# Minus the maximum from SBUF by four one-row matmuls, and a ring of six PSUM banks split into four and two

### Which function is being tuned?

```python
x = x + 0.5 * ffn(layernorm(x))
x = x + attn(layernorm(x))
x = x + 0.5 * ffn(layernorm(x))
# attn, for each of 2 batches and 4 key/value heads (8 passes):
scores = einsum('bkgqd,bkpd->bkgqp', rope(q), rope(k)) * D ** -0.5
probs = softmax(where(causal, scores, -1e30))
out = einsum('bkgqp,bkpd->bkgqd', probs, v)
```

### Which lines change?

- The diagonal matrix of a tile is used once: a new step `MINUS` multiplies it by ones into a bank, and ScalarE copies the 128 x 512 result to SBUF (`minus_max`, four slots).
- A new step `ADD` at the head of each group of four blocks opens the four banks with one matmul each: one row of ones and one row of `minus_max`, on partitions 0, 32, 64 and 96. `ST` then only adds its two matmuls.
- `ST` has four banks of its own, one for each block of the group. All other steps take two banks in turn.
- Rough scores are begun earlier (8 blocks and not 4 ahead of the tile's length), and those of four tiles, not three, belong to the end of the pass before.
- ScalarE copies the attention output straight into `attnT`, which VectorE then scales in place.

```diff
+SIDE = 2
-DIAG_SLOTS = 4
+MINUS_SLOTS = 4
-S_AHEAD = 3
+S_AHEAD = 4
...
             for u in range(S_AHEAD, tiles):
-                a = self.start[u] - u - 4
+                a = self.start[u] - u - 8
                 scores(u, max(a, 0), max(a + u, 2.5))
+                timed.append((max(self.start[u] - 6.5, 5.5), ("MINUS", u)))
...
+                if n > 0:
+                    self.steps.append(("ADD", g))
                 for i in range(n):
                     self.steps.append(("ST", GROUP * g + i))
...
+        self.side = RING if which == "first" else SIDE
+        others = [s for s in self.ring if s[0] != "ST"]
+        self.places = others + [None] * (-len(others) % self.side)
...
     def bank(self, s):
 
-        return self.place[s] % RING
+        if s[0] == "ST":
+            return s[1] % GROUP
+        return RING - self.side + self.place[s] % self.side
...
+                    elif s[0] == "MINUS":
+                        act.wait_ge(ring_ready, count("ring", plan.ready_no[s]))
+                        nc.scalar.copy(minus_max[:, s[1] % MINUS_SLOTS, :], ring_bank[plan.bank(s)][:, :]).then_inc(ring_emptied["act"], 1)
...
                 def take_ring_bank(s):
 
+                    if s[0] == "ST":
+                        pe.wait_ge(ring_emptied["exp"], count("exp", s[1] - GROUP + 1))
+                        return ring_bank[plan.bank(s)]
...
+                    elif s[0] == "MINUS":
+                        u = s[1]
+                        pe.wait_ge(diag_ready, count("diag", 0 if plan.blocks and u == S_AHEAD - 1 else plan.diag_no[u] + 1))
+                        nc.tensor.matmul(take_ring_bank(s)[:, :], ones_r[:, :], diag[:, :, :], start=True, stop=True).then_inc(ring_ready, 1)
+                    elif s[0] == "ADD":
...
+                        opened = [take_ring_bank(st) for st in these]
+                        for r, st in enumerate(these):
+                            row = slice(32 * r, 32 * r + 1)
+                            nc.tensor.matmul(opened[r][:, :], ones_r[row, :], minus_max[row, plan.blocks[st[1]][0] % MINUS_SLOTS, :],
+                                             start=True, stop=False)
                     elif s[0] == "ST":
 
                         i = s[1]
                         u, j = plan.blocks[i]
-                        if j == 0:
-                            pe.wait_ge(diag_ready, count("diag", plan.diag_no[u] + 1 if u >= S_AHEAD else u + 1 - S_AHEAD))
-                        sb_ = take_ring_bank(s)[:, :]
-                        nc.tensor.matmul(sb_, ones_r[:, :], diag[:, u % DIAG_SLOTS, :, :], start=True, stop=False)
+                        sb_ = ring_bank[plan.bank(s)][:, :]
```

More of the change, by code:

```diff
@@ L101, in __init__ @@
                 scores(u, 22 + u, 22.9 + u)
+                if u < S_AHEAD - 1:
+                    timed.append((24.1 + u, ("MINUS", u)))
             timed.sort(key=lambda x: x[0])
@@ L104, in __init__ @@
         else:
+            timed.append((1.5, ("MINUS", S_AHEAD - 1)))
             for t in range(AHEAD, tiles):
-                a = self.start[t] - t - 4
+                a = self.start[t] - t - 8
                 tile(t, max(a - 12, 0), max(a - 7.5, 2.5), max(a - 3.5, 5))
             for u in range(S_AHEAD, tiles):
-                a = self.start[u] - u - 4
+                a = self.start[u] - u - 8
                 scores(u, max(a, 0), max(a + u, 2.5))
+                timed.append((max(self.start[u] - 6.5, 5.5), ("MINUS", u)))
             for u in range(tiles):
@@ L114, in __init__ @@
                 if u < tiles - 1:
-                    timed.append((GROUP * (g + 3) + 1.5, ("Y", u)))
+                    timed.append((GROUP * (g + 3 if u >= 5 else g + 2) + 1.5, ("Y", u)))
             if which == "body":
@@ L121, in __init__ @@
                 for u in range(S_AHEAD):
-                    scores(u, *[(end - 7, end - 5), (end - 3.5, end - 1.5), (end + 5, end + 6)][u])
+                    if u < S_AHEAD - 1:
+                        scores(u, end - 9.5 + 2.2 * u, end - 8 + 2.2 * u)
+                        timed.append((end - 6.6 + 2.2 * u, ("MINUS", u)))
+                    else:
+                        scores(u, end + 5, end + 6)
             timed.sort(key=lambda x: x[0])
@@ L130, in __init__ @@
                 n = min(GROUP, end - GROUP * g)
+                done = 0
+                if n > 0:
+                    self.steps.append(("ADD", g))
                 for i in range(n):
@@ L134, in __init__ @@
                         self.steps.append(("ACC", GROUP * g + i - 2))
-                    self.steps += mine[len(mine) * i // n:len(mine) * (i + 1) // n]
+                    put = len(mine) * (i + 1) // n
+                    self.steps += mine[done:put]
+                    done = max(done, put)
                 if n <= 0:
@@ L161, in __init__ @@
         self.tile_no = {t: i for i, t in enumerate(projected)}
-        self.ring = [s for s in self.steps if s[0] in ("PROJ", "S", "Q", "K", "ST", "SUM", "Y")]
+        self.ring = [s for s in self.steps if s[0] in ("PROJ", "S", "Q", "K", "ST", "SUM", "Y", "MINUS")]
         self.ready_no = {s: i + 1 for i, s in enumerate(self.ring)}
-        self.places = self.ring + [None] * (-len(self.ring) % RING)
+        self.side = RING if which == "first" else SIDE
+        others = [s for s in self.ring if s[0] != "ST"]
+        self.places = others + [None] * (-len(others) % self.side)
+        for s in self.steps:
+            if s[0] == "MINUS" and self.blocks and s[1] != S_AHEAD - 1:
+                old = (s[1] - MINUS_SLOTS) % tiles
+                assert self.steps.index(s) > self.steps.index(("ADD", (self.start[old + 1] - 1) // GROUP))
         self.place = {s: i for i, s in enumerate(self.places) if s}
@@ L167, in __init__ @@
         for s in self.ring:
-            engine = "exp" if s[0] == "ST" else "act" if s[0] in ("PROJ", "Q", "K") else "dve"
+            engine = "exp" if s[0] == "ST" else "act" if s[0] in ("PROJ", "Q", "K", "MINUS") else "dve"
             count[engine] += 1
@@ L190, in occupant @@
     def occupant(self, e):
-        back = e - RING
+        back = e - SIDE
         while self.places[back] is None:
-            back -= RING
+            back -= SIDE
         engine, n = self.emptied[self.places[back]]
@@ L286, in macaron_block @@
         xn_first = sb("xn_first", [P, GT, D], F32)
-        diag = sb("diag", [P, DIAG_SLOTS, G, P], F32R)
+        diag = sb("diag", [P, G, P], F32R)
+        minus_max = sb("minus_max", [P, MINUS_SLOTS, G * P], F32R)
         rope_a = sb("rope_a", [P, RC], F32)
@@ L291, in macaron_block @@
         stage = sb("stage", [P, STAGE_SLOTS, G + 2, P], F32R)
-        attnT = sb("attnT", [P, 2, PAIRS * P], F32)
         recipT = sb("recipT", [P, PAIRS * P], F32)
@@ L299, in macaron_block @@
         chunk_max = sb("chunk_max", [P, 2, G, 4], F32)
-        attn_raw = sb("attn_raw", [P, 2, PAIRS * P], F32)
+        attnT = sb("attnT", [P, 2, PAIRS * P], F32)
         recip8 = sb("recip8", [P, 8], F32)
-        neg_max = sb("neg_max", [P, DIAG_SLOTS, G], F32)
+        neg_max = sb("neg_max", [P, G], F32)
         ident_r = sb("ident_r", [P, P], F32R)
@@ L609, in attention @@
                         act.wait_ge(pv_done, count("block", plan.start[u + 1]))
-                        act.wait_ge(attn_ready, count("unit", u - 1))
-                        nc.scalar.copy(attn_raw[:, u % 2, :], attn_bank[u % 2][:, 0:PAIRS * P]).then_inc(attn_raw_ready, 1)
+                        act.wait_ge(ring_ready, count("ring", plan.ready_no["Y", u - 2] if u >= 2 else 0))
+                        nc.scalar.copy(attnT[:, u % 2, :], attn_bank[u % 2][:, 0:PAIRS * P]).then_inc(attn_raw_ready, 1)
+                    elif s[0] == "MINUS":
+                        act.wait_ge(ring_ready, count("ring", plan.ready_no[s]))
+                        nc.scalar.copy(minus_max[:, s[1] % MINUS_SLOTS, :], ring_bank[plan.bank(s)][:, :]).then_inc(ring_emptied["act"], 1)
                     elif s[0] == "LNT":
@@ L773, in attention @@
                         u = s[1]
-                        slot, n = u % DIAG_SLOTS, plan.chunks(u)
+                        n = plan.chunks(u)
                         dve.wait_ge(ring_emptied["dve"], count("dve", plan.emptied["S", u, G - 1, n - 1][1]))
-                        nc.vector.tensor_reduce(neg_max[:, slot, :], chunk_max[:, u % 2, :, 0:n], AX_X, ALU.max,
+                        dve.wait_ge(diag_ready, count("diag", plan.diag_no[u]))
+                        nc.vector.tensor_reduce(neg_max[:, :], chunk_max[:, u % 2, :, 0:n], AX_X, ALU.max,
                                                 negate=True).then_inc(neg_done, 1)
                         dve.wait_ge(neg_done, count("diag", plan.diag_no[u] + 1))
[L779 to L782, removed]
+                        before = ("MINUS", (u - 1) % TILES)
+                        dve.wait_ge(ring_ready, count("ring", plan.ready_no[before] if plan.blocks or u > 0 else 0))
```

(29 more changed lines are left out.)

### What did one profiled run look like?

The page is one execution under the profiler, slowest core; times in us unless marked ns, Lnnn a source line. Parts: engine busy times, 40 slices in busy tenths (PEclk is TensorE's granted clock), DMA queues, the critical chain, the costliest instruction groups (busy, mean ns, idle before and its releaser), DMA issues.

```text
span 2537.9 us, 50244 instructions
## 1 busy us (share of the span) xinstructions
PE 2385.4 (94%) x12980; PEld 1696.7 (67%) x13092; DVE 1484.9 (59%) x3418; ACT 1040.4 (41%) x2131; POOL 1695.4 (67%) x1619
## 2 busy tenths in 40 slices
PE   7889998999899999999987999989998999999998
PEld 6667665766566666666866666657665766666667
DVE  5576645665466646664555665456645666466544
ACT  4334443443434444443433444434343444434433
POOL 5547785677667776776434577847785777667763
PEclk9999998999899999999999999989998999999989
DMA  4000000000000000000100000000000000000001
GB/s 129 0 1 2 1 1 2 1 1 2 2 1 2 1 1 1 1 1 1 50 18 1 1 1 2 1 2 1 1 1 2 2 1 1 1 1 1 1 1 33
DMA packets 11670, 17.86 MB, mean 7 GB/s; under 512 B 496, under 2 KB 10224, under 8 KB 11376
## 3 DMA queue, kind: packets, MB, share of 16 engines
q1 hardware_dynamic: 8448, 8.39, 1.0%
q0 software_dynamic: 1088, 3.67, 0.6%
q10 hardware_dynamic: 1840, 2.36, 0.3%
HBM read 10.22 MB, written 4.19 MB: 6 GB/s over the span
## 4 chain that ended last, share of the span: by engine, by line
PE 72%; issue 14%; POOL 7%; DVE 5%; DVEq 1%; ACT 0%; POOLq 0%; ACTq 0%
PE bank L990 18%; PE bank L975 17%; PE bank L973 11%; PE bank L963 9%; PE bank L938 6%; PE bank L1010 5%; POOL split L465 4%; PE bank L1002 2%; PE bank L949 2%; DVE attnT L797 2%; POOL work L508 1%; DVE recipT L788 1%; DVE recipT L792 1%; PE bank L876 0%; DVE bank L769 0%
## 5 line engine op out<-in xcount | busy, mean ns | idle before, releaser
L508 POOL TENSOR_TENSOR work<-work 128x512 f32<-128x512 f32 x960 | 1257.0, 1312 | 142.8 <-PE bank L1002 55.0
L622 ACT ACTIVATE work<-bank 128x512 f32<-128x512 f32 x1088 | 650.1, 599 | 854.2 <-PE bank L975 408.2
L975 PE MATMUL bank<-split 128*128 128x512 f32 x2176 | 684.4, 396 | 0.0
L766 DVE TENSOR_REDUCE chunk_max<-bank 128x1 f32<-128x512 f32 (+1 forms) x768 | 479.2, 641 | 257.7 <-PE bank L963 253.7
L990 PE MATMUL bank<-work,values 128*64 128x256 f32 x4352 | 529.2, 385 | 0.3 <-ACT work L622 0.3
L973 PE MATMUL bank<-diag,ones_r 128*128 128x512 f32 x1088 | 492.6, 453 | 37.0 <-ACT values L582 12.5
L963 PE MATMUL bank<-split 128*128 128x512 f32 (+2 forms) x1280 | 456.6, 402 | 4.8 <-DVE chunk_max L769 4.6
L975 PEld LDWEIGHTS bank<-split 128*128 128x128 f32 x2176 | 412.6, 190 | 70.2
L990 PEld LDWEIGHTS bank<-work,values 128*64 128x64 f32 x4352 | 287.9, 136 | 198.5 <-issue 54.1
L484 POOL TENSOR_TENSOR rotated<-rope_a,rope_b 128x320 f32<-128x320 f32 x128 | 111.5, 871 | 368.2 <-DVE rope_b L756 367.9
L769 DVE CUSTOM_DVE_ANT_0 bank<-bank,causal 128x384 f32<-128x384 f32 (+3 forms) x512 | 283.6, 563 | 119.3 <-PE bank L963 111.0
(11 more groups left out here) (77 smaller groups left out, 2163.7 us busy)
## 6 DMA issues: line engine op xcount, KB each, us to landing
res<-in_L_attn_hidden_states SPq DMA_DIRECT2D x8, 512.0 KB, 3.7
out<-res SPq DMA_DIRECT2D x8, 512.0 KB, 2.9
wqkv<-in_L_attn_Wq POOLq DMA_DIRECT2D x2, 512.0 KB, 8.8
wout<-in_L_attn_Wo POOLq DMA_DIRECT2D x4, 256.0 KB, 11.1
work<-in_L_ffn_w_gate ACTq DMA_DIRECT2D x1, 768.0 KB, 4.9
work<-in_L_ffn_w_up ACTq DMA_DIRECT2D x1, 768.0 KB, 7.9
work<-in_L_ffn_w_down ACTq DMA_DIRECT2D x1, 768.0 KB, 11.8
cos_t<-rope_cos POOLq DMA_DIRECT2D x1, 512.0 KB, 13.8
```

The lines of the kernel that those rows point to most:

```text
L508: nc.gpsimd.tensor_tensor(row_acc[:, u % 2, :], probsT[:, i % P_SLOTS, :], other, ALU.add).then_inc(added, 1)
L622: nc.scalar.activation(probsT[:, i % P_SLOTS, :], ring_bank[plan.bank(s)][:, :], ACT.Exp).then_inc(exp_done, 1)
L766: nc.vector.tensor_reduce(cell, src, AX_X, ALU.max).then_inc(ring_emptied["dve"], 1)
L975: last = nc.tensor.matmul(sb_, keys[:, part, j * P:(j + 1) * P], queries[:, :, u * P:(u + 1) * P], start=False, stop=(part == 1 and j < u))
```

### How fast was the old version?

| | |
|---|---|
| median of 3 runs | 2539.44 us (2535.99 to 2539.64) |
| profiled execution, its time | 2539.77 us |
| its span in the trace | 2537.9 us |
| TensorE matmul busy | 2385.4 us (94%), 12980 instructions |
| TensorE weight load busy | 1696.7 us (67%) |
| VectorE busy | 1484.9 us (59%) |
| ScalarE busy | 1040.4 us (41%) |
| GpSimd busy | 1695.4 us (67%) |
| share of TensorE in the chain that ended last | 72% |

### What was predicted before the run?

TensorE, busy 94%, was taken to bound the attention passes. Waits of 0.45 us against 0.2 us saved left 0.25 us a group, 30 to 70 us lost, less some vanishing score-bank waits: 2570 us, range 2480 to 2640.

### Did it help?

Slower: a run takes 12.3% more time than it did.

| | before | after |
|---|---|---|
| median | 2539.2 us (4 runs) | 2850.83 us (2849.76 to 2856.03, 4 runs) |
| ratio to before | | 1.1234, 95% interval 1.1215 to 1.1254 |
| span of the profiled execution | 2537.9 us | 2847.9 us |
| TensorE matmul busy | 2385.4 us (94%) | 2500.6 us (88%) |
| VectorE / ScalarE / GpSimd busy | 1484.9 / 1040.4 / 1695.4 us | 1501.5 / 1101.4 / 1682.4 us |

A forecast was written before the change was run, and what follows sets the result against it.

The forecast's parts named there:

- new waits a group: Two banks for all users but exact scores, about 7.5 users a group: 0.3 to 0.7 us, 0.45 taken; 80 to 190 in all.
- and more where projections stand: Waits for the two banks were to exceed 0.3 to 0.7 us a group where projections stand; no size given.
- The waits on score banks that would vanish: Some waits on score banks were to go away and lessen the loss of 30 to 70 us; no size given.
- A projection that holds its bank until it has been read: A projection holds its bank to the second rope product's end, over 2.5 us; only one other user gets a bank meanwhile.
- The saving: TensorE's gain at the score openings, after new matmuls: 0.05 to 0.3 us a group, 15 to 80 us in all.
- The four one-row matmuls with the return to full height: New opening of each group: 0.3 to 0.55 us for four matmuls, 0.2 us for the return, 0.5 to 0.75 together.
- What they replace: Four full matmuls of ones against the diagonal opening a group's score blocks: 0.23 us each, 0.92 us a group.
- The extra matmuls: 128 new full matmuls for the copy of minus the maximum in SBUF: 0.11 us a group.
- The way to the other side: Four matmuls fully abreast, second height change hidden, two banks' waits near 0.1 us a group: ends near 2475 us; faster had 0.36.

### Why was the prediction wrong?

**The main cause of the measured outcome.** The banks for projections, transposes, rough scores, sums and output went from a shared six to two of their own. With that split alone, on top of the new order of steps and with full-height opening matmuls, the kernel went from 2562.8 to 2863.0 us: 300 of the 312 us. The whole loss adds up: new order, 128 extra matmuls and their copies 24 us; the split 300 us; the one-row matmuls give back 12 us, which is no more than the spread of the runs with the split alone (2851.4 to 2865.7 us).

**The direction was right, the time was not.** 2570 us was forecast, 2480 to 2640, and 2850.8 us was measured.

**The step that failed: "I estimate 0.3 to 0.7 us of new waits a group, 80 to 190 us in all".** The forecast charged the two side banks with 0.45 us for each group of four blocks, and the split cost 300 / 272 = 1.10 us. The estimate spread the side users evenly, 7.5 a group. They do not lie so: the first three groups of a pass have 15, 11 and 12 of them, the last three, with what follows them, 14, 11 and 12, the other 28 have 6.5 on average. In the second pass, with six banks and then with the split, those 28 groups lost 20 us, 0.7 us each and so at the upper end of the estimate. The six dense groups lost 23 us, some 4 us each. There transposes, projections and rough scores follow each other with a block between them, and TensorE takes its steps in order: a user that finds no bank stops the exact scores behind it too, and ahead of their own banks the trace shows no wait for a read-out. The words "and more where projections stand" named the place and gave it no price. The clock came on top: its mean fell from 0.978 with six banks to 0.966 with the split, and sixteen value matmuls took 3.46 us in one slow place where they take 1.95 us at full clock. No term of the sum had it; I estimate its part at 41 us at most. The waits on score banks that would vanish had no price either: in the kernel before TensorE's matmuls stood 26 us for a bank ahead of the openings, and with the change the profile names none there.

**The mechanism was right, its size was not.** A projection that holds its bank until it has been read was named, with the second rope product as its end. The bank comes back only with ScalarE's copy of the values behind that product: in the example, which starts at 468.49, the product ends at 471.03 and the copy at 471.27. Ahead of the rough scores the weight loads stood 67 us for that copy in the changed kernel, and 24 us for that of the next pass's first tiles; the kernel before has no such wait ahead of its rough scores. That VectorE's reads were hidden by the number of banks was shown by cutting them to 128 columns, in one run each: 18 us faster with six shared banks, 123 us with four and two.

**The saving was larger than forecast, and did not become time.** The four one-row matmuls with the return to full height were put at 0.5 to 0.75 us. They take 0.54 us: the exact scores start 0.44 us after them, and the first exact-score matmul then takes 0.10 us more than usual. Two errors met in that estimate. It added the four weight loads one after another, and they take 0.19 us together; and it priced a load at 0.105 us from a row that shows six transposes' matmuls, where the six loads took 0.71 us. What they replace was put at 0.92 us and takes 1.03, as the first opening behind the half-width matmuls takes 0.34 us and not 0.23. So about 0.49 us a group is saved, 133 us in all, and with 30 us for the extra matmuls taken off still more than the 15 to 80 us of the forecast. The sum then set saving and waits against each other as if both were fixed. With full-height openings in place of the one-row ones the changed kernel took 2863.0 us, so 133 us less work gave about 12 us. With half of the rough scores left out and short reads it gave 49 us; there matmuls were busy 108 us less and TensorE stood idle 60 us longer. TensorE that arrives sooner waits longer, and the mean clock was lower too, 0.954 against 0.966 and 0.965 against 0.974. How the missing time divides between the two stays open. The extra matmuls were priced at 29 us, and new order, matmuls and copies together cost 24 us.

**The way to the other side**, four matmuls fully abreast, the second change of height hidden, waits near 0.1 us a group and 2475 us, came about in its first part alone. Only when the side banks' load was cut by 80 of 256 users and their reads shortened did the kernel get there, at 2484 us, with part of its work left out.

### What carries over to other kernels?

A ring of banks that everything shares is also the buffer that hides slow readers; before banks are reserved, go to the densest stretch of the order, list how long each user holds its bank from first matmul to last read, and walk them through the few banks that remain. An average over the kernel misses it: here the thinly used groups lost 0.7 us each and the dense ones 4 us, since TensorE works in order and one missing bank stops all that stands behind it. And work that is taken off the bottleneck engine is time only if the waits behind it are not filled up again: price both together, not one after the other.

### What did the runs show of the hardware?

Four one-row f32r matmuls on partitions 0, 32, 64 and 96, into four banks, ran beside each other: the four end 0.51 us after the first starts, where each lasts 497 ns (median), and their four weight loads took 0.19 us, where one takes 181 ns. The Trainium skill, "TensorE: Matmul & The Clock Gate", section "Part 3: Packing small matmuls — row/col tiling", states that matmuls in different row groups start some 4 ns apart, and that a weight load overlaps with running matmuls only where the row group differs. By that rule four would end 12 ns after one, and the trace agrees with 0.51 us.

Changing the array's shape is seen each time. The loads stood 0.39 us ahead of the one-row matmuls behind the half-width ones, as they had ahead of a full-height one, and 0.25 us on the way back. The first full-height matmul behind a change takes 0.34 us until the next one starts, and the others take 0.23 us (medians of 272 groups in the changed kernel and 256 with the split alone). The Trainium skill, "TensorEngine Tiling (Array Packing)", section "Key Properties", says that changing the tiling mode drains the engine; the idle 0.39 and 0.25 us agree with it. Its section "PSUM Bottleneck" says that "Tiling speeds up TensorE but not PSUM evacuation". The trace agrees: VectorE's read of a bank takes 642 ns where it took 641, and about 12 us came of the 133 us saved.
